# Loads of rows moved to the GpSimd queue, expert weights spread over four batches

## The edit

The rows are loaded by DMAs that GpSimd issues itself: two after the slots are known, and each next one in the fourth tile of the batch before it. The routing's counts move from `stage` and `x1` into `srow`, so expert weights can be loaded from batch 0 on, four in each of the batches 0 to 3. The low part of the first four experts is made by GpSimd, ahead of the scatters; VectorE makes the other twelve. The steps of the routing are packed into six passes in place of seven, and the choices come before the first split of x. In batches 0 to 3 the loads of the next rows and of `x1` come after the batch's first two expert loads.

```diff
-EXPERTS_FROM = [0, 0, 5, 10, 16]
...
-    counted = stage[:, :, :].rearrange("p two n -> p (two n)").rearrange("p (n c) -> p n c", n=3)
+    counted = srow[:, :, :, :].rearrange("p a t d -> p (a t d)").rearrange("p (n c) -> p n c", n=4)
...
-    rank = x1[:, 0:2, :].rearrange("p t d -> p (t d)").rearrange("p (t e) -> p t e", t=NT)
+    rank = counted[:, 3].rearrange("p (t e) -> p t e", t=NT)
...
-        def rows_of(b):
-            if b >= 2:
-                sp.wait_ge(scattered[b % 2], SCATTERS * (b // 2))
-            sp.dma_start(srow[:, b % 2], xn2_v[b]).then_inc(rows_in[b % 2], 16)
-
         def first_half(b, more):
-            load_next_xn(b, more)
-            if b == 0:
-                sp.wait_ge(slots_ready, 1)
-            load_x1(b)
-            for e in range(EXPERTS_FROM[b], EXPERTS_FROM[b + 1]):
-                if e >= 2:
-                    sp.wait_ge(w_split, e - 1)
-                sp.dma_start(stage[:, e % 2, :], experts[e]).then_inc(stage_in[e % 2], 16)
-                if e % 2 and e // 2 < B - 2:
-                    rows_of(e // 2 + 2)
+            for i in range(PER):
+                e = b * PER + i
+                if i == 2:
+                    load_next_xn(b, more)
+                    load_x1(b)
+                if 2 <= e < PER + 2:
+                    sp.wait_ge(pool_split, e - 1)
+                elif e >= PER + 2:
+                    sp.wait_ge(w_split, e - 1 - PER)
+                sp.dma_start(stage[:, i % 2, :], item(experts, e)).then_inc(stage_in[i % 2], 16)
...
-        for b in range(2):
-            rows_of(b)
...
         pool.memset(one_col, 1.0).then_inc(consts_done, 1)
+        for e in range(PER):
+            pool.wait_ge(w_hi_done, e + 1)
+            pool.tensor_tensor(out=expert(e, 1, 0, EW), in0=stage[:, e % 2, :], in1=expert(e, 0, 0, EW).bitcast(f32),
+                               op=ALU.subtract).then_inc(pool_split, 1)
         pool.wait_ge(slots_ready, 1)
+        for b in range(2):
+            pool.dma_start(srow[:, b], xn2_v[b]).then_inc(rows_in[b], 16)
         for n in range(NT):
             b, t = divmod(n, TB)
             if t == 0:
                 pool.wait_ge(rows_in[b % 2], 16 * (b // 2 + 1))
+            if t == 3 and 1 <= b < B - 1:
+                pool.wait_ge(scattered[(b - 1) % 2], SCATTERS * ((b - 1) // 2 + 1))
+                pool.dma_start(srow[:, (b - 1) % 2], xn2_v[b + 1]).then_inc(rows_in[(b - 1) % 2], 16)
...
         def sums():
...
-
-        def differences():
-            chain.step(dve.tensor_tensor(out=excl, in0=incl, in1=counts, op=ALU.subtract))
+            do(dve.tensor_tensor(out=excl, in0=incl, in1=counts, op=ALU.subtract))
+
+        def tiles_of_experts():
             do(dve.tensor_reduce(out=total[:, :], in_=counts, axis=AX.X, op=ALU.add))
...
             elif j == 2:
-                differences()
+                tiles_of_experts()
             elif j == 3:
-                tiles_of_experts()
+                slots_of_tokens()
             elif j == 4:
-                slots_of_tokens()
+                chosen_slots()
             elif j == 5:
-                chosen_slots()
-            elif j == 6:
-                slots_as_numbers()
+                weights()
...
-        def start(b):
-            if b == 0:
-                exponents()
-            split_xT(b)
-            if b == 0:
-                choices()
-
-        two_halves(start, first_half, tiles, second_half)
+        exponents()
+        choices()
+        two_halves(split_xT, first_half, tiles, second_half)
...
-            pe.wait_ge(w_split, E)
+            pe.wait_ge(pool_split, PER)
+            pe.wait_ge(w_split, E - PER)
```

More of the change, by code:

```diff
@@ L910, in build_ffn @@
     choices_ready, counts_ready, counts_left = sem("choices_ready"), sem("counts_ready"), sem("counts_left")
-    routing_steps, slots_ready, routed = sem("routing_steps"), sem("slots_ready"), sem("routed")
+    routing_steps, slots_ready, routed, pool_split = sem("routing_steps"), sem("slots_ready"), sem("routed"), sem("pool_split")
     y1_in, first_added, both_added, result_out = sem("y1_in"), sem("first_added"), sem("both_added"), sem("result_out")
@@ L1087, in shared @@
                     act.activation(h_hi[0:width(j - 1), j - 1, :], h[0:width(j - 1), (j - 1) % 2, :], ACT.Copy).then_inc(h_hi_done, 1)
-                if beside and j >= 1:
+                if beside and 1 <= j <= PER:
                     beside(j - 1)
@@ L1094, in split_expert @@
             def split_expert(i):
[L1095 to L1098, removed]
+                e = b * PER + i
+                act.wait_ge(stage_in[i % 2], 8 * (e - i % 2) + 16)
+                act.activation(expert(e, 0, 0, EW), stage[:, i % 2, :], ACT.Copy).then_inc(w_hi_done, 1)
             shared(b, more, split_expert)
@@ L1191, in sums @@
             do(dve.tensor_tensor_scan(flat(incl), one_col, flat(counts), 0.0, ALU.mult, ALU.add))
-        def differences():
-            chain.step(dve.tensor_tensor(out=excl, in0=incl, in1=counts, op=ALU.subtract))
+            do(dve.tensor_tensor(out=excl, in0=incl, in1=counts, op=ALU.subtract))
+        def tiles_of_experts():
             do(dve.tensor_reduce(out=total[:, :], in_=counts, axis=AX.X, op=ALU.add))
-        def tiles_of_experts():
             do(dve.tensor_scalar(out=tiles_i[:, :], in0=total[:, :], scalar1=float(P - 1), scalar2=None, op0=ALU.add))
@@ L1211, in chosen_slots @@
                 chain.step(dve.tensor_tensor(out=hot[:, c], in0=hot[:, c], in1=slot_of, op=ALU.mult))
-        def slots_as_numbers():
             chain.wait()
@@ L1267, in shared @@
                                       in1=h_hi[0:width(j - 1), j - 1, :].bitcast(f32), op=ALU.subtract).then_inc(h_split, 1)
-                if j >= 1:
+                if 1 <= j <= PER:
                     beside(j - 1)
@@ L1272, in shared @@
             if b == 0:
-                weights()
                 experts_of_tiles()
@@ L1298, in split_expert @@
             def split_expert(i):
[L1299 to L1303, removed]
+                e = b * PER + i
+                if e < PER:
+                    return
+                dve.wait_ge(w_hi_done, e + 1)
+                dve.tensor_tensor(out=expert(e, 1, 0, EW), in0=stage[:, i % 2, :], in1=expert(e, 0, 0, EW).bitcast(f32),
+                                  op=ALU.subtract).then_inc(w_split, 1)
             shared(b, more, split_expert)
@@ L1347, in add_old @@
             def add_old(t):
-                if t >= TB:
-                    return
                 if t == 0:
```

## What the kernel has to compute

```python
x = x + attention(layernorm(x))            # 16 heads of 16, causal
x2 = layernorm(x)
shared = silu(x2 @ shared_w_gate.T) * (x2 @ shared_w_up.T) @ shared_w_down.T   # width 704
shared = shared * sigmoid(x2 @ shared_gate_w.T)
probs = softmax(x2 @ gate_w.T)             # 16 experts
rw, sel = top_k(probs, 2);  rw = rw / rw.sum(-1)
g, h = split(x2 @ w_gate_up[e], 2)         # for the chosen experts e, 2 x 128 wide
out = sum over the two e of rw * ((silu(g) * h) @ w_down[e])
x = x + out + shared
```

## The kernel as it stood

| | |
|---|---|
| median of 3 runs | 887.82 us |
| profiled execution, its own time | 887.82 us |
| its span in the trace | 886.1 us |
| TensorE matmuls busy | 760.0 us (86%) |
| VectorE busy | 523.9 us (59%) |
| ScalarE busy | 401.2 us (45%) |
| GpSimd busy | 356.9 us (40%) |
| DMA, mean | 177 GB/s |
| scatters of rows (GpSimd), share of the chain that ended last | 4% |

### One profiled run, no edit

The page is one execution under the profiler, slowest core; times in us unless marked ns, Lnnn a source line. Parts: engine busy times, 40 slices in busy tenths (PEclk is TensorE's granted clock), DMA queues, the critical chain, the costliest instruction groups (busy, mean ns, idle before and its releaser), DMA issues. The chain is left out here.

```text
span 886.1 us, 16353 instructions
## 1 busy us (share of the span) xinstructions
PE 760.0 (86%) x5618; PEld 574.5 (65%) x5619; DVE 523.9 (59%) x1158; ACT 401.2 (45%) x777; POOL 356.9 (40%) x658
## 2 busy tenths in 40 slices
PE   2588998998989999898978588989699999799996
PEld 1355565565655656556444367768599999678885
DVE  5366776667776667667572349445544544356666
ACT  3125555446555464555556132433445655432331
POOL 3204446256462553625346123757600000054664
PEclk9779999999999999999988868999889999989998
DMA  5668375483655826537122121966745455445654
GB/s 143 237 235 289 120 254 176 168 286 121 239 174 178 289 95 244 191 145 262 49 81 82 62 93 56 299 230 239 244 139 171 159 164 176 157 141 177 194 165 141
DMA packets 99316, 156.52 MB, mean 177 GB/s; under 512 B 7600, under 2 KB 75184, under 8 KB 95024
## 3 DMA queue, kind: packets, MB, share of 16 engines
q1 hardware_dynamic: 93104, 138.84, 46.9%
q0 software_dynamic: 6144, 16.79, 5.7%
HBM read 85.08 MB, written 70.25 MB: 175 GB/s over the span
## 5 line engine op out<-in xcount | busy, mean ns | idle before, releaser
L609 DVE TENSOR_REDUCE neg_max<-ps_w 128x1 f32<-128x512 f32 (+3 forms) x352 | 201.0, 632 | 70.3 <-PE ps_w L711 70.2
L546 ACT ACTIVATE probs<-ps_w 128x512 f32<-128x512 f32 x320 | 168.3, 610 | 40.8 <-PE ps_w L724 39.6
L408 POOL TENSOR_TENSOR pool_scratch<-minus_half 1x1 f32<-1x1 f32 x190 | 34.8, 183 | 283.7 <-ACT probs L546 206.6
L1065 POOL DMA_INDIRECT srow<-yg_dram,slots x64 | 64.5, 1008 | 176.1 <-DMA yg_dram<-y 135.8
L438 POOL TENSOR_SCALAR_AFFINE_SELECT probs<-probs 128x256 f32<-128x256 f32 (+1 forms) x224 | 93.7, 429 | 0.0
L735 PE MATMUL ps_w<-probs,v_aug 128*32 128x512 f32 (+3 forms) x1024 | 84.1, 474 | 5.9 <-POOL probs L438 5.8
L1051 POOL DMA_INDIRECT xg_dram<-srow,slots x64 | 66.3, 1037 | 53.1 <-DVE slots L1218 27.4
L191 PE MATMUL ps_f<-stacks 128*128 128x512 f32 x176 | 73.8, 419 | 12.6 <-DVE xT_lo_f L1236 7.2
L1082 ACT ACTIVATE silu<-ps_f 128x512 f32<-128x512 f32 (+1 forms) x48 | 28.5, 594 | 106.1 <-PE ps_f L193 106.1
L192 PE MATMUL ps_f<-xT_lo_f,stacks 128*128 128x512 f32 x176 | 72.0, 409 | 0.0
L193 PE MATMUL ps_f<-stacks 128*128 128x512 f32 x176 | 71.6, 407 | 0.0
(11 more groups left out here) (165 smaller groups left out, 1840.8 us busy)
## 6 DMA issues: line engine op xcount, KB each, us to landing
qk_dram<-projected SPq DMA_DIRECT2D x96, 256.0 KB, 4.0
stacks<-qk_dram SPq DMA_DIRECT2D x16, 1024.0 KB, 6.0
xg_dram<-zeros SPq DMA_DIRECT2D x20, 512.0 KB, 10.5
srow<-xg_dram SPq DMA_DIRECT2D x40, 256.0 KB, 2.8
q_st<-qk_dram SPq DMA_DIRECT2D x8, 1024.0 KB, 4.8
k_st<-qk_dram SPq DMA_DIRECT2D x8, 1024.0 KB, 8.2
projected<-experts SPq DMA_DIRECT2D x16, 384.0 KB, 4.3
yg_dram<-projected SPq DMA_DIRECT2D x20, 256.0 KB, 2.2
```

The lines of the kernel that those rows point to most:

```text
L408: ticks = Ticks(pool, pool_ticks, lambda: pool.tensor_tensor(out=pool_scratch[:, 0:1], in0=minus_half[0:1, 0:1], in1=minus_half[0:1, 0:1], ...
L546: act.activation(probs[:, g, p * PAIR + half * BANK:p * PAIR + (half + 1) * BANK], ps_w[:, plan.bank(kind, which, half), :], ACT.Exp).then ...
L609: dve.tensor_reduce(out=neg_max[u][:, qt, first:first + len(heads)], in_=bank[:, 0:len(heads) * width].rearrange("p (h n) -> p h n", h=len ...
L1065: pool.indirect_dma_start(out=back[:, m % TB, c, :], out_offset=None, in_=yg_rows, in_offset=bass.IndirectOffsetOnAxis(ap=slots[:, c, n:n ...
```

## Forecast, written ahead of the run

The prediction took GpSimd's queue of scatters to bound the kernel where the change acts: first scatter at 549, plus 82 of scatters, 24 of stops and 6 until rows arrive, starts the tiles at 661, 18.6 us later: 906 us, 893 to 922.

## On the chip

New time over old: 1.0175, so slower.

The changed kernel takes 902.7 us (median of 4 runs, 901.51 to 903.96) against 887.54 us for the kernel before: ratio 1.0175, 95% interval 1.0151 to 1.0199. It is 15.2 us slower.

The account below looks back on a forecast made before the run.

Parts of the forecast that it names:

- The scatters bound this stretch, not TensorE.: Before the tiles, 64 scatters on GpSimd's queue need 81 us; TensorE, done with four batches, waits 6.3 us for rows.
- The first two loads can't start before the slots are known, so the first scatter comes about 5.5 us after the slots.: After the routing: slots at about 543.5, two issues and a 4 us landing, first scatter at 549, 4 us later.
- Each later load has two scatters, 2.5 us, to hide behind, and leaves a stop of about 4 us with its issue, 24 us over six loads in place of 7.: In the scatters: issue of 1 to 2 us plus landing of 4 to 6 us, six stops, 24 us against 7.
- GpSimd's four splits fit ahead of the slots and cost nothing, and the slots come 1.5 us earlier.: In the routing: splits of about 1.8 us each fit ahead of the slots, which come at about 543.5 instead of 545.0.
- The forecast's sum.: Start of the tiles: 549 + 82 + 24 = 655, then 6 us, gives 661 against 642.4, 18.6 us later.
- The other side, row loads landing in 3 us and the stops vanishing.: In the scatters: they end near 632, the 6.3 us wait vanishes, about 883 us; faster by over 0.3% given 0.07.

## Review

### Why the prediction was right in its total and wrong in three of its terms

The prediction said 906 us (893 to 922), slower; the kernel takes 902.7 us against 887.5 before. The main cause is the one it named: the rows that GpSimd scatters are now loaded too late. With the loads alone moved onto GpSimd's queue the kernel before went from 886.8 to 901.5 us, and with only the loads given back to SyncE the changed kernel went from 902.7 to 890.9 us. The rest comes from slots that are known 4.0 us later, because GpSimd's subtractions held VectorE up in the routing. For that the prediction's sum had put nothing.

- *The scatters bound this stretch, not TensorE.* Right. TensorE finished its first half 2.4 us sooner than before (117.3 us after the start of the feed-forward part against 119.7) and then waited 25.1 us for rows instead of 6.3. The tile stage and all behind it kept their length, 243.4 against 243.7 us.
- *The first two loads can't start before the slots are known, so the first scatter comes about 5.5 us after the slots.* Right in its size: 5.3 us, against 0.5 before. The prediction added two issues to a landing of 4 us; in the trace the landing took 4.5 us and both issues (1.84 us together) lay inside it.
- *Each later load has two scatters, 2.5 us, to hide behind, and leaves a stop of about 4 us with its issue, 24 us over six loads in place of 7.* The mechanism was right, the size was not: 10.2 us of stops and 4.8 us of issues (0.8 each), 15.0 us. The landing itself was as set, 4 to 6 us: over the six loads it was 5.1 us in the mean. But the prediction added 1 to 2 us for the issue to it, and the issue lies inside the landing and takes 0.8 us. 5.1 less the 2.5 us of two scatters leaves 2.5 us a load, 15 for six. When the loads alone were moved, with all 16 expert loads still in the three batches beside the scatters, stops and issues came to 23.6 us, near the forecast, but for another reason: the six loads took 6.4 us to land in the mean. What made them slower there is not shown. The lead itself was tested by issuing each load one tile earlier: the stops shrank to 1.6 us and the kernel took 893.9 us. The Trainium skill, "DMA: Bandwidth & Descriptors", section "Anatomy of one DMA — SWDGE (gpsimd) path", fits such a DMA with 2.0 us plus its bytes over 436 GB/s; by that these 512 KB would take an estimated 3.2 us. The landings here were longer, 4.2 to 7.3 us for all eight, and the measurement decides.
- *GpSimd's four splits fit ahead of the slots and cost nothing, and the slots come 1.5 us earlier.* This step failed: the slots came 4.0 us later. The splits were done in time, but each held up a VectorE instruction until it ended, three of the routing and one that stands between its steps. The scan took 2.87 us instead of 1.22, a difference 2.17 instead of 0.69, a cast of 16 columns 1.69 instead of 0.17, a low part 1.63 instead of 0.68: 5.6 us in all. With the four splits left out all of them had their old durations, and the slots came 1.4 us earlier than in the kernel before, as forecast for the routing by itself. The Trainium skill, "SBUF — State Buffer", section "Who interferes with whom", says that a VectorE instruction with two SBUF inputs shares a read port with a GpSimd instruction that reads SBUF, and that whichever starts first keeps it to its end. By that rule the trace agrees for the scan, the difference and the low part, and also for the product of `ps_f` and `silu`, which has one SBUF input and ran at 0.69 us inside the fourth split. The cast has one SBUF input too and was held all the same, so two inputs are not the whole condition.
- *The forecast's sum.* The first tile was set 18.6 us later and came 16.4 us later. That it came so near is in part luck, as its misses cancel: 9.0 us too much for the stops and issues (24 against 15.0), 5.5 us too little for the slots, 2.4 us too little for the scatters themselves (82 against 84.4, the 99.4 us from first to last less the 15.0), and 1.1 us too much in two smaller terms. The 82 rests on 1.26 us for each scatter. In the kernel before, the same run took 90.9 us with 7.1 of waiting, 83.8 without it, as some scatters take up to 1.67 us instead of 0.96. With the loads given back to SyncE and the four splits left out at once the kernel took 883.9 us against 884.6 before (ratio 0.9986, 0.9962 to 1.0009), so nothing else of the change costs time that the runs could tell. A shorter first half of TensorE gains nothing either: it ends 7.4 us sooner there, and the wait for scattered rows grows from 6.3 to 12.3 us.
- *The other side, row loads landing in 3 us and the stops vanishing.* It did not come about: none of GpSimd's eight loads of rows landed in under 4.2 us.

### What to carry to other kernels

Before a load is moved behind a wait or onto another queue, compare its time to landing with the work that stands between its issue and its use: here 2.5 us of work hid a load of 4.2 to 7.3 us, and one tile more of lead gave back 8.8 us.

### What the runs showed of the hardware that was not expected

Four VectorE instructions that began while GpSimd subtracted in SBUF stood still until GpSimd was done, even a cast of 128 x 16 elements (1.69 us instead of 0.17); a product with one input in PSUM did not (0.69 us). The reverse was seen too: the fourth subtraction, which began during a VectorE sum of two SBUF tiles, took 2.38 us instead of 1.83. A DMA of 512 KB issued by GpSimd occupies it for 0.8 us, less than one of its indirect DMAs of 128 rows (0.96 us).
